# Four output matrices per head group summed by accumulating DMA loads, and the output product three tiles behind its projection

### What does this kernel compute?

```
q    = LN(x) @ Wq.T + bq                        # only every 4th head is used: 8 of 32
sig  = elu(q) + 1
num  = sig @ M[h];  den = sig . z[h] + 1e-6      # 8 heads of 128
out  = repeat(num / den, 4 heads) @ Wo.T         # 32 heads of 128 -> 512
x    = x + LN(out)
```

### What was edited?

The slices are laid out by copy instead of by head. The first copy of all heads is loaded by four plain loads of two heads each; GpSimd (POOL) then issues three rounds of four accumulating loads, each of which adds the next copy to what lies in SBUF, and waits for the round before. The sums on DVE and POOL are gone. The eight small products move to stages 2 and 3, four in each. The output product of tile `i-3` stands in stage `i`, so the loop has 11 stages instead of 10, and `sigt` has two buffers. The FFN enters at stages 9 and 10. The first two FFN weight chunks are loaded without a wait.

```diff
-WO_BUFS = 4
-WSUM_BUFS = 3
-HEADS_AT = (0, 2, 5, 8)
+CHUNK = 2
+CHUNKS = H0 // CHUNK
+WSUM_BUFS = 2
+LAG = 3
+HEADS_AT = {2: (0, 1, 2, 3), 3: (4, 5, 6, 7)}
+ENTER_FFN = NT + LAG - 2
...
-        wo0_raw = at("wo0_raw", b_at, 0, [P, WO_BUFS, G0, HID])
-        m_raw = at("m_raw", c_at, 40, [P, H0, D0])
-        m_hi = at("m_hi", c_at, 44, [P, H0, D0], F32R)
-        m_lo = at("m_lo", c_at, 48, [P, H0, D0], F32R)
-        wsum_hi = at("wsum_hi", c_at, 32, [P, WSUM_BUFS, HID], F32R)
-        wsum_lo = at("wsum_lo", c_at, 52, [P, WSUM_BUFS, HID], F32R)
+        wo0_sum = at("wo0_sum", b_at, 0, [P, H0, HID])
+        m_hi = at("m_hi", b_at, 16, [P, H0, D0], F32R)
+        m_lo = at("m_lo", b_at, 20, [P, H0, D0], F32R)
+        wsum_hi = at("wsum_hi", b_at, 24, [P, WSUM_BUFS, HID], F32R)
+        wsum_lo = at("wsum_lo", b_at, 28, [P, WSUM_BUFS, HID], F32R)
...
+        sigt_hi = at("sigt_hi", c_at, 78, [P, 2, H0, P], F32R)
+        sigt_lo = at("sigt_lo", c_at, 86, [P, 2, H0, P], F32R)
...
+            sp.dma_start(x[:, 2, :], A["x"][0, 2 * P:3 * P, :]).then_inc(x_in[2], 16)
+            for c in range(CHUNKS):
+                h = slice(c * CHUNK, (c + 1) * CHUNK)
+                sp.dma_start(wo0_sum[:, h], A["wo0"][0, :, h]).then_inc(wo0_in[c], 16)
             sp.dma_start(z_b[:], A["z"].broadcast_to([P, H0 * D0])).then_inc(bz_in, 16)
+            sp.dma_start(m_raw[:], A["m"]).then_inc(m_in, 16)
+            for t in range(3, NT):
+                sp.dma_start(x[:, t, :], A["x"][0, t * P:(t + 1) * P, :]).then_inc(x_in[t], 16)
             sp.dma_start(mask_raw[:], A["c_masks"]).then_inc(mask_in, 16)
-            sp.dma_start(m_raw[:], A["m"]).then_inc(m_in, 16)
-            for h in range(H0):
-                if 1 <= h < NT - 1:
-                    sp.dma_start(x[:, h + 1, :], A["x"][0, (h + 1) * P:(h + 2) * P, :]).then_inc(x_in[h + 1], 16)
-                if h >= WO_BUFS:
-                    sp.wait_ge(wsum_lo_ready[h % 2], (h - WO_BUFS) // 2 + 1)
-                sp.dma_start(wo0_raw[:, h % WO_BUFS], A["wo0"][h].rearrange("p (g n) -> p g n", g=G0))\
-                  .then_inc(wo0_in[h % WO_BUFS], 16)
-                if h == 1:
-                    sp.dma_start(lnw[:], A["lnw"].broadcast_to([P, HID])).then_inc(lnw_in, 16)
+            sp.dma_start(lnw[:], A["lnw"].broadcast_to([P, HID])).then_inc(lnw_in, 16)
             sp.dma_start(kbias[:], A["c_kbias"]).then_inc(tab_in, 16)
             sp.dma_start(w0[:], A["c_w0"]).then_inc(tab_in, 16)
             sp.dma_start(iota[:], A["c_iota"]).then_inc(tab_in, 16)
             for c in range(2 * NJ):
-                if c == 0:
-                    sp.wait_ge(mw_ready, H0)
-                    for q in range(2):
-                        sp.wait_ge(wsum_lo_ready[q], H0 // 2)
+                if c == RAW_BUFS - 1:
+                    sp.wait_ge(sig_ready, NT)
                 if c >= RAW_BUFS:
                     sp.wait_ge(wf_ready, c - RAW_BUFS + 1)
                 sp.dma_start(wf_raw[:, c % RAW_BUFS, :], A["wf"][c % NJ]).then_inc(wf_in[c % RAW_BUFS], 16)
...
-            def wo_sum(h):
-
-                dve.wait_ge(wo0_in[h % WO_BUFS], 16 * (h // WO_BUFS + 1))
-                w = wo0_raw[:, h % WO_BUFS]
-                link(dve.tensor_tensor(w[:, 0:2], w[:, 0:2], w[:, 2:4], ALU.add))
-                dve.tensor_tensor(w[:, 0], w[:, 0], w[:, 1], ALU.add).then_inc(wsum_ready[0], 1)
...
+            for i in range(NT + LAG):
+                if i == ENTER_FFN + 1:
                     hidden(0)
-                if 3 <= i:
-                    pre_stats(1, i - 3)
+                if LAG < i:
+                    pre_stats(1, i - LAG - 1)
                 if i + 2 < NT:
                     pre_stats(0, i + 2)
-                if 3 <= i:
-                    pre_norm(1, i - 3)
-                first, last = (HEADS_AT[i], HEADS_AT[i + 1]) if i < 3 else (0, 0)
+                if LAG < i:
+                    pre_norm(1, i - LAG - 1)
+                heads = HEADS_AT.get(i, ())
                 if i == 0:
-                    wo_sum(0)
                     dve.wait_ge(mask_in, 16)
                     dve.tensor_copy(masks[:], mask_raw[:]).then_inc(mask_ready, 1)
-                    wo_low(0)
-                if i == 1:
-                    wo_sum(4)
-                    wo_low(2)
-                    wo_low(4)
-                if i == 2:
-                    wo_low(6)
-                if i < NT:
+                for h in heads:
+                    if h % 2 == 0:
+                        wo_low(h)
+                    if h == heads[1]:
+                        if i < NT:
+                            q_bias(i)
+                        mw_low(heads[0])
+                        mw_low(heads[1])
+                if not heads and i < NT:
                     q_bias(i)
-                for h in range(first, min(first + 2, last)):
-                    mw_low(h)
                 if i + 2 < NT:
                     pre_norm(0, i + 2)
                 if i < NT:
                     sigma(i)
-                for h in range(first + 2, last):
+                for h in heads[2:]:
                     mw_low(h)
-                if i == 0:
-                    wo_sum(2)
-                if i == 1:
-                    wo_sum(6)
-                if 2 <= i:
-                    post_stats(0, i - 2, Y0[i % 2])
-                if 3 <= i:
-                    pre_lo(1, i - 3)
+                if LAG <= i:
+                    post_stats(0, i - LAG, Y0[(i - LAG) % 2])
+                if LAG < i:
+                    pre_lo(1, i - LAG - 1)
...
+                if t >= 2:
+                    act.wait_ge(y_done[0], t - 1)
+                split_hi(sigt_hi[:, t % 2], SIGT.rearrange("p a (h n) -> p (a h) n", h=H0 // 2), sigt_hi_ready)
...
+            def wo_high(h):
+                act.wait_ge(wo0_added[h // CHUNK], 16 * (G0 - 1))
+                if h >= WSUM_BUFS:
+                    act.wait_ge(mw_done, h - WSUM_BUFS + 1)
+                split_hi(wsum_hi[:, h % WSUM_BUFS], wo0_sum[:, h], wsum_hi_ready)
+
+            def mw_high(h):
+                act.wait_ge(mw_done, h + 1)
+                split_hi(mw_hi[:, h, :], Y0[h % 2], mw_hi_ready)
+
+            for i in range(NT + LAG):
+                heads = HEADS_AT.get(i, ())
+                for h in heads[:2]:
+                    wo_high(h)
...
-            def wo_sum(h):
-
-                pool.wait_ge(wo0_in[h % WO_BUFS], 16 * (h // WO_BUFS + 1))
-                w = wo0_raw[:, h % WO_BUFS]
-                link(pool.tensor_tensor(w[:, 0:2], w[:, 0:2], w[:, 2:4], ALU.add))
-                pool.tensor_tensor(w[:, 0], w[:, 0], w[:, 1], ALU.add).then_inc(wsum_ready[1], 1)
+            def wo_add(g):
+
+                for c in range(CHUNKS):
+                    h = slice(c * CHUNK, (c + 1) * CHUNK)
+                    if g == 1:
+                        pool.wait_ge(wo0_in[c], 16)
+                    else:
+                        pool.wait_ge(wo0_added[c], 16 * (g - 1))
+                    pool.dma_start(wo0_sum[:, h], A["wo0"][g, :, h], accum_op=ALU.add).then_inc(wo0_added[c], 16)
...
+            wo_add(1)
             pool.wait_ge(m_hi_ready, 1)
             pool.tensor_tensor(m_lo[:], m_raw[:], f32(m_hi[:]), ALU.subtract).then_inc(m_ready, 1)
-            for i in range(NT + 2):
-                if 3 <= i:
-                    pre_scale(1, i - 3)
+            for i in range(NT + LAG):
+                if LAG < i:
+                    pre_scale(1, i - LAG - 1)
                 if i + 2 < NT:
                     pre_scale(0, i + 2)
-                if 3 <= i:
-                    weigh(i - 3)
-                if i == 0:
-                    wo_sum(1)
-                    wo_low(1)
-                if i == 1:
-                    wo_low(3)
-                    wo_sum(5)
-                if i == 2:
-                    wo_low(5)
-                    wo_low(7)
+                if LAG < i:
+                    weigh(i - LAG - 1)
+                if i < 2:
+                    wo_add(2 + i)
+                for h in HEADS_AT.get(i, ()):
+                    if h % 2:
+                        wo_low(h)
                 if i < NT:
                     pool.wait_ge(sig_ready, i + 1)
                     if i:
                         pool.wait_ge(den_ready, i)
                     pool.tensor_tensor(prod[:], sig[:, i % 2, :], z_b[:], ALU.mult).then_inc(prod_ready, 1)
-                if i < 2:
-                    wo_sum((3, 7)[i])
-                if 2 <= i:
-                    post_scale(0, i - 2)
-                    add(0, i - 2)
-                if NT - 1 <= i <= NT:
-                    weight_lo(i - NT + 1)
+                if LAG <= i:
+                    post_scale(0, i - LAG)
+                    add(0, i - LAG)
+                if ENTER_FFN - 1 <= i <= ENTER_FFN:
+                    weight_lo(i - ENTER_FFN + 1)
...
+                heads = HEADS_AT.get(i, ())
+                if 0 in heads:
```

(137 more changed lines are left out.)

### What does the profiler show before the change?

How to read it: one execution, slowest core, us unless ns; L and a number is a source line. 1 busy time by engine, 2 the same in 40 slices (tenths; PEclk the granted TensorE clock), 3 DMA queues, 4 the chain that set the end, 5 groups by cost and what they waited for, 6 DMA issues and landing times.

```text
span 858.4 us, 10274 instructions
## 1 busy us (share of the span) xinstructions
PE 778.2 (91%) x3880; PEld 541.1 (63%) x3880; DVE 515.8 (60%) x925; ACT 379.1 (44%) x648; POOL 274.9 (32%) x229
## 2 busy tenths in 40 slices
PE   4467998989999999999899899999999999999984
PEld 3345887867788778777788554555545454344773
DVE  4894876345432536544466687787877777153664
ACT  3253555432334333232334445555565556785112
POOL 1663555644356375332500110022000103021134
PEclk9667999999999999999999899999999999999998
DMA  8622000332223232310000110000000000000011
GB/s 323 264 107 110 1 1 1 124 112 88 97 73 111 74 110 74 109 40 0 1 1 3 51 39 1 3 3 16 34 1 1 2 1 0 13 1 1 1 38 61
DMA packets 11698, 44.86 MB, mean 52 GB/s; under 512 B 1953, under 2 KB 2849, under 8 KB 10369
## 3 DMA queue, kind: packets, MB, share of 16 engines
q1 hardware_dynamic: 11648, 44.21, 14.4%
HBM read 41.84 MB, written 2.10 MB: 51 GB/s over the span
## 4 chain that ended last, share of the span: by engine, by line
PE 70%; DVE 14%; issue 5%; ACT 5%; POOL 3%; DMA 1%; SPq 1%; POOLq 0%; ACTq 0%; PEldq 0%; DVEq 0%
PE psum L1224 10%; PE psum L1226 9%; PE psum L1225 9%; PE psum L1463 9%; PE psum L1475 8%; PE psum L1363 7%; DVE hid_lo L600 6%; PE psum L1229 6%; PE psum L1253 3%; PE psum L1255 3%; PE psum L1254 3%; PE psum L1366 2%; PE psum L1466 2%; DVE rowmax L715 1%; DMA x<-in_x 1%
## 5 line engine op out<-in xcount | busy, mean ns | idle before, releaser
L1032 ACT ACTIVATE probs<-psum 128x512 f32<-128x512 f32 x288 | 164.7, 602 | 122.8 <-PE psum L1463 80.4
L715 DVE TENSOR_REDUCE rowmax<-psum 128x1 f32<-128x512 f32 (+3 forms) x304 | 186.3, 656 | 52.6 <-PE psum L1366 35.1
L1051 POOL TENSOR_TENSOR rstd<-ve,mhalf 128x1 f32<-128x1 f32 x64 | 39.5, 617 | 334.5 <-DVE ve L509 326.2
L1463 PE MATMUL psum<-qt,kt 128*128 128x512 f32 x288 | 127.8, 464 | 4.7 <-ACT probs L1032 4.0
L600 DVE TENSOR_TENSOR hid_lo<-hid,hid_hi 128x512 fp32r<-128x512 f32 x28 | 75.3, 2690 | 94.1 <-ACT hid_hi L836 94.1
L1363 PE MATMUL psum<-kt,qt 128*128 128x512 f32 (+3 forms) x384 | 126.9, 389 | 0.3
L1086 POOL TENSOR_TENSOR wf_lo<-wf_raw,wf_hi 128x1536 fp32r<-128x1536 f32 x28 | 98.5, 3517 | 85.3 <-ACT wf_hi L836 85.1
L836 ACT ACTIVATE wf_hi<-wf_raw 128x1536 fp32r<-128x1536 f32 x28 | 41.6, 1487 | 132.7 <-PE psum L1226 127.1
L1463 PEld LDWEIGHTS psum<-qt,kt 128*128 128x128 f32 x288 | 53.9, 191 | 70.9 <-ACT probs L1032 59.5
L1253 PE MATMUL psum<-mt_hi,wf_hi 128*128 128x512 f32 x224 | 87.7, 391 | 2.0 <-POOL wf_lo L1086 1.7
L1255 PE MATMUL psum<-mt_hi,wf_lo 128*128 128x512 f32 x224 | 87.2, 389 | 0.0
(11 more groups left out here) (167 smaller groups left out, 1372.8 us busy)
## 6 DMA issues: line engine op xcount, KB each, us to landing
wf_raw<-in_wf SPq DMA_DIRECT2D x28, 768.0 KB, 4.3
wo_raw<-in_wo SPq DMA_DIRECT2D x9, 1024.0 KB, 7.2
x<-in_x SPq DMA_DIRECT2D x8, 256.0 KB, 10.1
wq_raw<-in_wq SPq DMA_DIRECT2D x4, 512.0 KB, 7.3
out<-x SPq DMA_DIRECT2D x8, 256.0 KB, 2.0
we_raw<-in_we SPq DMA_DIRECT2D x4, 382.0 KB, 3.6
wkv_raw<-in_wkv SPq DMA_DIRECT2D x1, 1088.0 KB, 4.8
qbias<-in_c_qbias SPq DMA_DIRECT2D x1, 768.0 KB, 6.4
```

The lines of the kernel that those rows point to most:

```text
L715: dve.tensor_reduce(rowmax[:, b, part, q, j:j + nh], s1_bank(use)[:, 0:nh * kw].rearrange("p (h k) -> p h k", h=nh), X, ALU.max)\
L1032: act.activation(probs[:, use % P_BUFS, :], s2_bank(use), ACT.Exp).then_inc(p_ready, 1)
L1463: ins = pe.matmul(dst, kt[:, p, cols(kb)], qt[:, 4 * g:4 * g + 4, cols(t)], start=True, stop=not diagonal, skip_group_check=True)
```

### How fast was the old version?

| | |
|---|---|
| time, median of 3 runs | 859.68 us (858.12 to 861.62) |
| span of the profiled execution | 858.4 us |
| busy in it: PE, DVE, ACT, POOL | 778.2, 515.8, 379.1, 274.9 us |
| mean granted TensorE clock | 0.962 |
| loads of the four slices | 8 of 1024 KB |
| sums on POOL, first (1024-wide) step, 4 heads | 2.5 to 3.4 us each |
| sums on DVE, first (1024-wide) step, 4 heads | 1.2 to 3.0 us each |

### What was expected?

Behind the entry TensorE was taken as the limit, so only the entry and stage count could move. Gains of 5.8 and about 1 us, less 2.5, made about 4 us: 859.7 less 4, predicted 855 us, range 844 to 869.

### What happened to the run time?

Change in run time: +1.2%.

The change made the kernel slower by 10.4 us, or 1.2%: 870.59 us median (869.61 to 874.33) against 860.18 us for the kernel before, measured beside it; ratio 1.0122, 95% interval 1.0093 to 1.0152. The forecast was 855 us with a range of 844 to 869. The profiled execution spans 868.7 us, 10.3 us more than the 858.4 us of before.

The account below looks back on a forecast made before the run.

Parts of the forecast that it names:

- behind the entry TensorE is the limit: After the entry TensorE is busy most or all the time, 7.63 of 10 us even in the thin stage.
- the projection done ahead: In the entry, projection 3 goes before the first output product: 5.8 us of matmuls plus about 1 us of transposes gained.
- the added thin stage: At the block's end, one more stage with only an output product, charged 2.5 us of idle TensorE.
- The condition that the product starts where it did: In the entry, the gain assumed the first output product still starts at about 73.69 us; predicted 69 to 80, middle 74.
- the first head is whole at 37 to 48 us: In the entry, the first head's sum is complete at 37 to 48 us, after three rounds from a base landed at 20.
- a round takes 5 to 11 us: In the entry, each dependent round of accumulating loads, 2.1 MB, was estimated at 5 to 11 us.
- from the first whole head to the first output product it takes some 30 us: In the entry, eight heads and two projections stand between these points, some 30 us by durations like those seen.
- The named way to the other side: Entry: accumulating loads at half rate or less hold POOL; product at 84 us, time 866 us; chance of slower overall 0.26.

### Why was the prediction wrong?

The forecast was 855 us; the changed kernel took 870.6 us, against 860.2 us before.

**The main cause.** The first output product, which ends the entry of the kernel, starts at 90.4 us instead of 73.7 us. About half of these 16.7 us is DVE's in-order wait of 27.8 us for the attention masks, a load that the change put behind others and that the accumulating loads then stretched: with the mask copy moved two stages back and nothing else, the product starts at 81.8 us and the kernel takes 861.2 us instead of 870.6. The other half is the rate of the accumulating loads: with the twelve loads made plain as well (the sum left out), it starts at 73.6 us and the kernel takes 853.0 us. With plain loads and the copy where it was, it starts at 78.2 us and takes 859.1 us, so the two overlap: slow rounds are also part of why the masks came so late. The two FFN weight chunks that the change sends during the rounds share the DMA engines with them. No run varied that, so their part in the second half stays open.

**That behind the entry TensorE is the limit, so that only the entry and the number of stages move the time: right in the main.** After the start of the first output product 784.7 us remained before, and 777.8 to 779.5 us in all six profiles of kernels with the lag.

**That the projection done ahead is worth 6.8 us and the added thin stage costs 2.5 us, about 4 us in all: right in kind, too small in size.** The trace showed 6.4 us behind the entry. The two thin stages, with an output product and no projection, cost 5.7 us of TensorE's time between 150 and 170 us, where the one of before cost 2.4 us, so 3.3 us is what the added stage took by these stretches. The forecast's term of 6.8 us less this 3.3 would give 3.5 us; the other 2.9 us lie in TensorE's busy time. From the first output product to the end, the kernel before and the changed one show (columns as in the busy time by stretch: length, busy PE, PEld, DVE, ACT, POOL, clock, DMA share, GB/s):

```profile
73.69:858.40 784.71, 740.50 (x3760) 513.31 (x3760) 462.44 (x863) 349.28 (x599) 238.13 (x202) 0.98 0.11 38
90.38:868.70 778.32, 730.63 (x3724) 505.38 (x3724) 455.24 (x852) 343.10 (x587) 233.10 (x199) 0.98 0.11 36
```

TensorE is busy 9.9 us less, where the forecast's term for the projection and its transposes (the 36 instructions less) was 6.8 us, and idle 3.5 us more. Part of the 9.9 us is the clock: in the kernel before its granted mean fell to 0.66 (a mix of the two levels, 1.2 and 2.4 GHz) from 148.7 to 153.7 us, right behind a wait of 2.4 us in the thin stage, and in the changed kernel it was 1.00 from 100 to 200 us. That is not steady from kernel to kernel: with the mask copy moved it fell to 0.75 in 160 to 170 us, and TensorE's busy time behind the entry was 732.0 us. So a part of the gain behind the entry is luck: it hangs on the clock, for which the forecast had no term. The condition that the product starts where it did was the weak part: with the lag alone on the kernel before, the product started 4.2 us later, since TensorE did the projection between the eight small products and it, and the time did not change (859.5 us, ratio 0.9994).

**That the first head is whole at 37 to 48 us: wrong, and this is the step that failed.** ACT could take the first summed head only at 60.1 us. The figures do not add up either: three rounds of 5 to 11 us from a base landed at 20 us end at 35 to 53 us, not at 37 to 48. The estimate counted the bytes and the dependence of the rounds, but not that POOL issues the third round in program order behind its work for tile 0, and that this work waited for DVE, which waited for the masks. The third round was issued at 54.2 us. The diff showed both pieces, the mask load moved behind the tiles of x and the wait for it in stage 0, and the forecast's sum had no term for it. Of the 12.1 us past 48, 8.2 are the wait for the masks: with the mask copy moved and nothing else the first head was taken at 51.9 us.

**That a round takes 5 to 11 us: too short by over 1 us at the upper end.** With the mask copy moved, loads of the first two rounds stood in the chain with 12.6 and 12.3 us, beside other loads. The twelve loads cost the DMA engines 31.6 us when they accumulate and 16.5 us when they are plain, so accumulating takes 1.9 times the DMA time.

**That from the first whole head to the first output product it takes some 30 us: right.** It was 90.4 - 60.1 = 30.3 us, and 29.9 us with the mask copy moved. This hid a second weakness. In the kernel before, five of the eight products were done by 52.3 us, beside the loads and sums of the others. In the changed kernel all eight stand behind the third round, since a sum is whole only when its third addition has landed. Even with plain loads and the masks out of the way the first head is taken at 42.4 us and the product starts at 73.6 us, where it started before: in none of these runs did the DVE and POOL time freed by the removed sums bring the first output product forward. That the late sums are the reason is the reading that fits these times; no run made them whole earlier.

**The named way to the other side** (accumulating loads at half rate or less, POOL standing in them, product at 84 us, 866 us) was the right mechanism for half of the later start. The rate was 0.52 of the plain one, and with the mask copy moved the product started at 81.8 us, though the time was then 861.2 us. What it lacked was the wait for the masks, which took the time past the stated range of 844 to 869 us. The ends of that range were not worked out: a start at 69 to 80 us and a gain of 4 us behind it give about 850 to 861.

The Trainium skill, in "DMA: Bandwidth & Descriptors", section "SWDGE vs HWDGE vs iDMA", says that a DMA engine takes turns between the queues fed by GpSimd and those fed by the other engines. The traces agree as far as they go; single turns are not in them. In the changed kernel the mask load was issued on SyncE's queue at 14.5 us and landed at 43.6, while a load that POOL's queue got at 18.45 us had landed by 31.29, when POOL issued the next addition to the same heads. The mask load took 29.0 us beside accumulating loads, and 16.6 us when those were plain.

### What carries over to other kernels?

When loads are reordered, look for every wait on them in the program order of each engine, also of those that the stage does not need: a copy of 0.36 us held DVE for 27.8 us here. Move such a wait back to its first use before judging the rest of a change.

An accumulating load takes a sum off the compute engines, but here it cost 1.9 times the DMA time of a plain one; each round had to wait for the one before, and every result was whole only at the end of the last. At the entry of this kernel, where the DMA engines were already full, it competed with the loads that everything waited for. A stretch with slack on the DMA engines and results needed late should suit it better; no run tried one.

A deeper lag can gain only where the work pulled ahead fills idle time of the engine. With the lag alone it stood in program order behind the same late products, and was mostly just moved: 859.5 us, no difference.

### What did the runs show of the hardware?

- Twelve loads of 512 KB each from HBM, 6.29 MB: 199 GB/s accumulating, 381 GB/s plain, by the engines' own time. During the accumulating rounds the total of both queues was 239 to 262 GB/s in each 10 us from 20 to 40 us, against 386 to 407 with plain rounds.
- The third round of the changed kernel ran alone, since the 2.1 MB moved from 54 to 68 us are its own bytes, and was as slow: 160 to 213 GB/s in each 2 us from 58 to 66 us, with the DMA engines full. So the low rate needs no second queue beside it.
- Issuing one of them held POOL for 0.87 us at the median when it accumulated, and for 0.54 us when it was plain.
